# GroupNorm and attention on feature maps: reordered head, a tail by pairs of score tiles, and the permutation of u moved to its reader

## What was changed

The first x is loaded in two halves ahead of the weights, each set of weights has its own semaphore, and the residual loads come later. The variance of x0, the scaling, and the mean, centring and squares of x1 are placed ahead of batch 0; in batch 0 the transposes of tiles 0 to 2 are issued a step later. From batch 2 on, sums and sums of squares are taken over both channel halves in one instruction and reduced by one matmul. The u matmul reads z in natural order; the addition of the bias permutes it. The second half of the last value products is done in four parts: first the columns of score tiles 4 and 5, then those of 6 and 7, each over two halves of the keys; the output of each pair is stored by itself.

```diff
-AHEAD = [("mean", 0), ("var", 0), ("u", 0), ("u", 1)]
-MIDDLE = {0: [("u", 2)], 1: [("u", 3)], 2: [("var", 1), ("v", 0)], 3: [("v", 1)],
+AHEAD = [("mean", 0), ("var", 0), ("u", 0), ("u", 1), ("mean", 1)]
+MIDDLE = {0: [("u", 2)], 1: [("u", 3), ("var", 1)], 2: [("v", 0)], 3: [("v", 1)],
           4: [("v", 2)], 5: [("u", 0)], 6: [("u", 1)], 7: [("mean", 2), ("v", 3)]}
-SLOTS = {"first": {**MIDDLE, 0: [("mean", 1), ("u", 2)]}, "middle": MIDDLE,
+SLOTS = {"first": {0: [], 1: [("var", 1), ("u", 2)], 2: [("u", 3)], 3: [("v", 0)], 4: [("v", 1)],
+                   5: [("u", 0), ("v", 2)], 6: [("u", 1)], 7: [("mean", 2), ("v", 3)]},
+         "middle": MIDDLE,
...
+def pieces(nb):
+    return 2 if isinstance(nb, int) and nb < 2 else 1
+def summed(nb):
+    return 2 * nb + 2 if pieces(nb) == 2 else nb + 3
...
+        def natural(ap):
+            return ap.rearrange("p (i s r) -> p i s r", s=TH, r=Q32)
+        def tiled(ap):
+            return ap.rearrange("p (s i r) -> p i s r", s=TH, r=Q32)
+        def of_pair(ap, m):
+            return ap.rearrange("p (i m x) -> p m i x", i=QUADS, m=2)[:, m]
...
-            sp.dma_start(front[:, 0], x_dram[0]).then_inc(x_in, 16)
-            for h in range(2):
-                sp.dma_start(resid[:, h], x_dram[0, :, :, h * HALF:(h + 1) * HALF]).then_inc(resid_in[h], 16)
-            sp.wait_ge(x_in, 16)
+            for k in range(KC):
+                sp.dma_start(front[:, 0, k], x_dram[0, :, k]).then_inc(x0_in[k], 16)
+            sp.wait_ge(x0_in[0], 16)
+            for k in range(KC):
+                sp.dma_start(bq_sb[:, k:k + 1], b_q.rearrange("(k p a) -> k p a", p=P, a=1)[k]).then_inc(rel_in, 16)
+            sp.dma_start(wv_sb[:], w_v.rearrange("(k p) c -> p k c", p=P)).then_inc(wv_in, 16)
+            sp.wait_ge(x0_in[1], 16)
             sp.dma_start(front[:, 1], x_dram[1]).then_inc(x_in, 16)
+            for k in range(KC):
+                sp.dma_start(bv_sb[:, k:k + 1], b_v.rearrange("(k p a) -> k p a", p=P, a=1)[k]).then_inc(bv_in, 16)
             batch(0, 0, first=True)
...
+            for m in range(2):
+                for c in range(KC):
+                    sp.wait_ge(tail_out, 2 * m + c + 1)
+                    sp.dma_start(of_pair(out_dram[B - 1, :, c, HALF:], m), of_pair(resid[:, 1, c, :], m)).then_inc(stored[1], 16)
...
-                pe.wait_ge(sumsq_done if var else sum_done, (nb + 1) * KC)
+                pe.wait_ge(sumsq_done if var else sum_done, summed(nb))
                 stage_bank(stage_use(b, which, part_of))
-                for k in range(KC):
+                for k in range(pieces(nb)):
                     mm = pe.matmul(bank_of(which, part_of)[:, 0:GROUPS], share[:], part[:, int(var), k, :],
-                                   start=(k == 0), stop=(k == KC - 1))
+                                   start=(k == 0), stop=(k == pieces(nb) - 1))
                 mm.then_inc(stat_mm, 1)
...
-                half = [by_tile(zz[:, z, k, n * HALF:(n + 1) * HALF]) for zz in (z_hi, z_lo) for k in range(KC)]
+                half = [zz[:, z, k, n * HALF:(n + 1) * HALF] for zz in (z_hi, z_lo) for k in range(KC)]
...
+            def tail_product(m, a):
+                q = 2 * m + a
+                if a == 0:
+                    pe.wait_ge(exp_done, B * T - 1 + m)
+                pe.wait_ge(pt_lo_done, B * UNITS - 4 + q + 1)
+                dst = [scores[m][:, c * HALF:c * HALF + HALF // 2] for c in range(KC)]
+                hi, lo = [half[:, q % 2].rearrange("p j (i x) -> p (j i x)", i=QUADS).rearrange("p (j i) -> p j i", j=4)
+                          for half in (pt_hi, pt_lo)]
+                for c in range(KC):
+                    w = slice(c * P, (c + 1) * P)
+                    for j in range(4):
+                        t = 4 * a + j
+                        pe.matmul(dst[c], v_hi[:, t, w], hi[:, j], start=(t == 0), stop=False)
+                        pe.matmul(dst[c], v_hi[:, t, w], lo[:, j], start=False, stop=False)
+                        mm = pe.matmul(dst[c], v_lo[:, t, w], hi[:, j], start=False, stop=(t == T - 1))
+                    if a == 1:
+                        mm.then_inc(tail_mm, 1)
+                if a == 0:
+                    mm.then_inc(pv_done, 1)
...
-            prepare_rest()
-            pe.wait_ge(prep_read, 2)
+            prepare_bias()
+            prepare_v()
+            pe.wait_ge(prep_read, 1)
             u_chunk(0, 0, 0, 0, "ahead")
             u_chunk(0, 0, 0, 1, "ahead")
+            group_stat(0, ("mean", 1), "ahead")
             batch(0, 0, "first")
...
+            for s in range(2):
                 value_product(B, s, "tail")
+            for m in range(2):
+                for a in range(2):
+                    tail_product(m, a)
...
                 act.preload_act_table(ACT.Exp)
+                act.wait_ge(x0_in[0], 16)
+                for tile, src in ((wq_sb, w_q), (wk_sb, w_k)):
+                    act.dma_start(tile[:], src.rearrange("(k p) c -> p k c", p=P)).then_inc(wqk_in, 16)
+                act.dma_start(rel_sb[:, :, 0:H], rel_h.rearrange("a (k p) b h -> p k (a b h)", p=P)).then_inc(rel_in, 16)
+                act.dma_start(rel_sb[:, :, H:], rel_w.rearrange("a (k p) w b -> p k (a w b)", p=P)).then_inc(rel_in, 16)
...
+            def first_batch():
+                for s in range(STEPS):
+                    if s == 7:
+                        turned_high(0, s)
+                    exponent(0, s, True)
+                    normalise(0, s)
+                    if s == 6:
+                        turned_high(0, s)
+                    stage_high(0, s, "first")
+                    if s in (3, 4):
+                        z_high(1, 1, s - 3, True)
+                    if s == 5:
+                        turned_high(0, s)
+                for k in range(KC):
+                    square(2, 0, k)
...
-                    if s == 7 and part_of not in ("late", "last"):
-                        square(b + 2, z, 0)
+                        z_high(b + 1, (z + 1) % 2, s - 3, False)
+                    if s == 7 and part_of == "middle":
+                        for k in range(KC):
+                            square(b + 2, z, k)
...
+            def prepare_r(m, n):
+                dve.wait_ge(prep_read, 3)
+                rows = relq[:, m, H + n * (W // 2):H + (n + 1) * (W // 2)]
+                dve.tensor_tensor(r_bias[:, m, n * HALF:(n + 1) * HALF].rearrange("p (w h) -> p w h", h=H),
+                                  rows.unsqueeze(2).to_broadcast([P, W // 2, H]),
+                                  relh_kb[:, m, :].unsqueeze(1).to_broadcast([P, W // 2, H]), ALU.add).then_inc(prep_read, 1)
+            def sum_x(nb, z, k=None):
+                if k is None or nb > 0:
+                    dve.wait_ge(x_in, nb * 16)
+                else:
+                    dve.wait_ge(x0_in[k], 16)
+                src = whole(front[:, z]) if k is None else front[:, z, k]
+                dve.tensor_reduce(part[:, 0, k or 0, :], grouped_sum_view(src), AX.XY, ALU.add).then_inc(sum_done, 1)
+            def sum_squares(nb, k=None):
+                dve.wait_ge(squared, nb * KC + (KC if k is None else k + 1))
+                src = whole(squares[:]) if k is None else squares[:, k]
+                dve.tensor_reduce(part[:, 1, k or 0, :], grouped_sum_view(src), AX.XY, ALU.add).then_inc(sumsq_done, 1)
...
+                dve.tensor_tensor(tiled(u_sum[:, c % 2, :]), natural(bank_of(("u", c), part_of)[:]),
+                                  natural(r_bias[:, m, n * HALF:(n + 1) * HALF]), ALU.add).then_inc(stage_read, 1)
...
+            def finish_tail(m, c):
+                dve.wait_ge(tail_mm, 2 * m + c + 1)
+                if m == 0 and c == 0:
+                    dve.wait_ge(resid_in[1], B * 16)
+                dst = of_pair(resid[:, 1, c, :], m)
+                dve.scalar_tensor_tensor(out=dst, in0=scores[m][:, c * HALF:c * HALF + HALF // 2].rearrange("p (i x) -> p i x", i=QUADS), scalar=bv_sb[:, c:c + 1],
+                                         in1=dst, op0=ALU.add, op1=ALU.add).then_inc(tail_out, 1)
...
+            def first_batch():
+                for s in range(STEPS):
+                    row_max(0, s)
+                    if s == 7:
+                        turned_low(0, s)
+                    if s in (1, 2, 3):
+
+                        turn(0, s - 1, True)
+                    if s == 0:
+                        sum_squares(1, 0)
+                    invert(0, s)
+                    if s == 0:
+                        sum_squares(1, 1)
+                        prepare_low(1, wvt_lo, wvt_hi, sums[:, 0, :])
+                        for m in range(KC):
+                            prepare_r(m, 1)
+                    if s == 1:
+                        read_var(0, 1, "first")
+                    if s == 4:
+                        z_low(1, 1, 0)
+                    if s == 6:
+                        sum_x(2, 0)
+                    if s == 7:
```

(166 more changed lines are left out.)

60 lines of the change are left out of this document (41 added, 19 removed).

## The program it belongs to

```python
z = group_norm(x, groups=16, eps=1e-5)          # mean and variance of each batch and group: over 256 channels, w, and 2 of h
zf = z.reshape(32, 256, 1024)
q = einsum('oc,bcn->bon', Wq, zf) + bq
k = einsum('oc,bcn->bon', Wk, zf)
v = einsum('oc,bcn->bon', Wv, zf) + bv
rel = (rel_h + rel_w).reshape(256, 1024)
attention = softmax(einsum('bci,bcj->bij', q, k) + einsum('cp,bcj->bpj', rel, q), axis=-1)
out = x + einsum('bcj,bij->bci', v, attention).reshape(x.shape)
```

## Where the time went without the edit

| what | number |
|---|---|
| median of 3 runs | 1857.3 us (1854.95 to 1857.74) |
| the profiled execution, its span | 1858.92 us, 1857.1 us |
| mean granted TensorE clock | 0.989 of full |
| busy: PE / VectorE / ScalarE / GpSimd | 98% / 88% / 60% / 32% |
| PE busy in 0 to 32.1 us, granted clock | 12.5 us, 0.85 |
| PE busy in 32.1 to 95 us, granted clock | 50.95 of 62.9 us, 0.86 |
| PE busy in 95 to 1780 us, granted clock | 1685.0 of 1685 us, 1.00 |
| PE busy in 1830 to 1857.2 us, granted clock | 16.55 of 27.2 us, 0.77 |
| one score matmul (L337, z_lo), mean in 150 to 1780 us | 391 ns |
| one u matmul (L309), mean in 150 to 1780 us | 396 ns |
| u addition on VectorE (L571), mean in 150 to 1780 us | 649 ns |

### Its profile

How to read it: one execution, slowest core, us unless ns; L and a number is a source line. 1 busy time by engine, 2 the same in 40 slices (tenths; PEclk the granted TensorE clock), 3 DMA queues, 4 the chain that set the end, 5 groups by cost and what they waited for, 6 DMA issues and landing times.

```text
span 1857.1 us, 25461 instructions
## 1 busy us (share of the span) xinstructions
PE 1813.1 (98%) x8732; PEld 1524.3 (82%) x8732; DVE 1635.9 (88%) x1690; ACT 1119.3 (60%) x1411; POOL 595.7 (32%) x291
## 2 busy tenths in 40 slices
PE   5799999999999999999999999999999999999997
PEld 4688888888888888888888888888888888888885
DVE  6789998989999898999889999899999889988874
ACT  2566566566566666666666666666666666666653
POOL 2333323333323333323333233333233333233300
PEclk8899999999999999999999999999999999999998
DMA  2345555545545544545544554544554544554453
GB/s 87 91 119 120 136 126 141 139 124 118 141 124 134 149 124 110 148 126 129 150 127 106 145 134 124 145 126 112 141 142 124 139 122 123 132 146 129 109 128 92
DMA packets 119222, 236.07 MB, mean 127 GB/s; under 512 B 11936, under 2 KB 12704, under 8 KB 119200
## 3 DMA queue, kind: packets, MB, share of 16 engines
q1 hardware_dynamic: 117264, 234.92, 49.8%
q10 hardware_dynamic: 1936, 0.85, 0.2%
HBM read 67.96 MB, written 33.55 MB: 55 GB/s over the span
## 4 chain that ended last, share of the span: by engine, by line
PE 95%; DVE 2%; ACT 1%; DMA 1%; POOL 0%; issue 0%; ACTq 0%; SPq 0%; DVEq 0%
PE scores L337 37%; PE sums L359 12%; PE sums L361 12%; PE sums L360 12%; PE stage L320 4%; PE stage L321 3%; PE stage L322 3%; PE stage L308 3%; PE stage L310 3%; PE stage L309 3%; PE stage L292 1%; DVE blocks L600 1%; DMA rel_sb<-in_L_conv_rel_w 1%; ACT probs L458 0%; DVE neg_max L605 0%; ACT probs L463 0%
## 5 line engine op out<-in xcount | busy, mean ns | idle before, releaser
L600 DVE STREAM_TRANSPOSE blocks<-probs 128x1024 f32<-128x1024 f32 x256 | 520.1, 2032 | 101.5 <-ACT probs L463 100.0
L458 ACT ACTIVATE probs<-scores,neg_max 128x1024 f32<-128x1024 f32 x256 | 285.2, 1114 | 235.3 <-DVE neg_max L605 234.6
L722 POOL TENSOR_TENSOR u_lo<-u_sum,u_hi 128x512 fp32r<-128x512 f32 x126 | 163.3, 1296 | 799.9 <-ACT u_hi L432 799.9
L359 PE MATMUL sums<-pt_hi,v_hi 128*128 128x512 f32 x1024 | 399.8, 390 | 8.3 <-DVE resid L616 6.4
L360 PE MATMUL sums<-pt_lo,v_hi 128*128 128x512 f32 x1024 | 399.5, 390 | 0.0
L361 PE MATMUL sums<-pt_hi,v_lo 128*128 128x512 f32 x1024 | 399.4, 390 | 0.0
L590 DVE TENSOR_TENSOR pt_lo<-pt_raw,pt_hi 128x1024 fp32r<-128x1024 f32 x256 | 330.9, 1293 | 37.4 <-ACT pt_hi L452 36.7
L463 ACT ACTIVATE probs<-probs,row_inv 128x1024 f32<-128x1024 f32 x256 | 295.0, 1152 | 74.8 <-DVE row_inv L610 74.8
L605 DVE TENSOR_REDUCE neg_max<-scores 128x1 f32<-128x1024 f32 x256 | 312.2, 1219 | 28.5 <-PE scores L337 25.8
L337 PE MATMUL scores<-z_hi,u_hi 128*128 128x512 f32 x1024 | 321.7, 395 | 2.0 <-DVE u_lo L576 2.0
L337 PE MATMUL scores<-z_lo,u_hi 128*128 128x512 f32 x1024 | 319.1, 392 | 0.0
(11 more groups left out here) (57 smaller groups left out, 2281.6 us busy)
## 6 DMA issues: line engine op xcount, KB each, us to landing
pt_raw<-blocks SPq DMA_DIRECT2D x512, 256.0 KB, 4.7
front<-in_x SPq DMA_DIRECT2D x32, 1024.0 KB, 8.1
resid<-in_x SPq DMA_DIRECT2D x64, 512.0 KB, 5.5
out<-resid SPq DMA_DIRECT2D x63, 512.0 KB, 5.1
out<-resid SPq DMA_DIRECT2D x2, 256.0 KB, 2.1
wq_sb<-in_L_conv_Wq ACTq DMA_DIRECT2D x1, 256.0 KB, 6.1
wk_sb<-in_L_conv_Wk ACTq DMA_DIRECT2D x1, 256.0 KB, 8.0
wv_sb<-in_L_conv_Wv ACTq DMA_DIRECT2D x1, 256.0 KB, 9.5
```

The source lines that it names most:

```text
L359: pe.matmul(sums[:, c, :], v_hi[:, t, w], pt_hi[:, slot, j, :], start=(t == 0), stop=False)
L458: act.activation(probs[:, s % 2, :], scores[s % 2][:], ACT.Exp, bias=neg_max[:, s % 2:s % 2 + 1], accum_out=row_sum[:, s % 2:s % 2 + 1]).t ...
L600: dve.transpose(blocks[:, slot, :, :, at], probs[:, s % 2, :].rearrange("p (t r q) -> p q t r", q=QUADS, r=Q32)).then_inc(turned, 1)
L722: pool.tensor_tensor(u_lo[:, m, at], u_sum[:, c % 2, :], u_hi[:, m, at].bitcast(F32), ALU.subtract).then_inc(u_ready, 1)
```

## Measured

The edit hardly moved the run time (-0.41%).

The changed kernel takes 1848.92 us, the median of five runs (1847.88 to 1850.67), against 1857.3 us, now of five runs too (1854.95 to 1857.74): a ratio of 0.9959, 95% interval 0.9948 to 0.997. It is faster, but by 8.4 us and not by the 31 us forecast.

A forecast was written before the change was run, and what follows sets the result against it. The prediction took TensorE, always busy in the middle, to bound the kernel: 1857.3 - 10.8 (statistics) - 3 (u matmuls) - 10 (head) - 8 (tail) = 1825.5. It predicted 1826 us, 8 times in 10 between 1813 and 1840.

The forecast's parts named there:

- head: Start of the kernel: first score tile read about 6 us sooner, first batch about 4 us more, together 10 us.
- tail: End of the kernel: 6.4 us of idle and some 2.5 us of slow matmuls go, last store about 1; together 8.
- u permutation: u matmuls, 396 ns against 391: natural-order z gives 5 ns x 768, 3 to 4 us; permuting moves to VectorE, which has slack.
- a gain of 10.8 us: Middle batches: one matmul call per GroupNorm statistic instead of two, 60 statistics at 0.18 us each, 10.8 us saved.
- TensorE is busy all the time at the granted clock of 1.00, so there only fewer or shorter matmuls count: Middle, 95 to about 1780 us: TensorE taken as always busy, so only fewer or shorter matmuls save time.
- The matmul saving: Middle batches: four instructions of one statistic hold TensorE 0.36 us, two cost 0.18 us; 10.8 us over 60 statistics.
- The rival: Middle: ScalarE's wait for GpSimd and VectorE's merged sum cost TensorE 1.1 us a batch, 1860 us; slower by over 0.2%: 0.04.
- The store in pieces: Tail: the last store in 256-byte pieces gives back about 1 us of the gain.

## Looking back

### Why the prediction was wrong

**The main cause.** The forecast was 1826 us, the measurement 1848.9. The difference lies in the middle batches, in the merging of the sums over both channel halves, together with the new places of the sums of squares. With the middle batches' statistics put back as they were, and head, tail and u permutation left changed, the kernel took 1831.8 us: what was counted as a gain of 10.8 us costs 17.1 us.

**Wrong: "TensorE is busy all the time at the granted clock of 1.00, so there only fewer or shorter matmuls count".** This is the step that failed. The forecast gave VectorE's longer chain no term. TensorE at 100% said that VectorE kept up, not by how much. VectorE waited for scores only 23.3 us in the 1630 us from 150 to 1780 us, under 1 us a batch; the trace of the kernel before showed that, and the forecast did not use it. The matmul saving is real, even larger than forecast: a statistic holds TensorE 0.14 us instead of 0.36, which is 0.45 us a batch and not 0.36. But a new wait took more than that. In each batch the value matmul stands until VectorE has emptied the PSUM banks, 0.7 us of idle time (19.6 us in 1630), some 0.86 us from matmul start to matmul start. The batch grew from 56.01 to 56.28 us. Undoing the u permutation alone, which makes TensorE's matmuls longer, did not make the changed kernel slower (1845.5 us): its own work no longer set the pace.

**Why two half sums were cheaper than one.** A half sum has a duration of 1.2 us, the merged one 2.26 to 2.28. From start to start VectorE spends 1.13 us on a half that runs straight on and 2.18 to 2.19 us on the merged sum, so a merge saves it under 0.1 us. But one half stood in a gap that is there anyway: VectorE waits up to 1.3 us for ScalarE's normalisation ahead of the transpose. A merged sum overruns that by about 1 us. The other half stood at the end of a step, while ScalarE wrote u_hi and pt_hi, the high parts of u and of the turned probabilities. Without it VectorE waits 0.52 us for pt_hi, and the subtraction that makes their low part, pt_lo, runs beside GpSimd's and takes 1.47 us instead of 1.21. Such overlaps rose from two to four in a batch. In the middle batches the waits for pt_hi rose from 21.7 to 90.2 us, those for scores fell from 23.3 to 0. No run separates the longer waits from the overlaps. The Trainium skill, Perfetto Trace Analysis, section Optimizing Scalar/DVE Operations, states that larger operations can improve throughput "if the engine is saturated", and that breaking instructions up may let work finish sooner where VectorE causes bubbles on others without being saturated. These runs agree with the second: at 88% busy, VectorE did better with the pieces.

**The two sides of the merge.** With only the mean merged, 1834.0 us; with only the squares' side changed, 1842.1 us; with both, 1848.9 us; with neither, 1831.8 us. The first cost is small: there VectorE's waits for scores went from 13.7 us to 0, so slack absorbed part of it, and the second change no longer finds that slack. With only the squares' side changed TensorE no longer waited for the banks to be emptied, but 5.4 us in all for the mean's second half sum. The squares' side holds the merged sum, its slot and ScalarE's second square at the end of step 7, where ScalarE waits 0.77 us for GpSimd. In a kernel with the merged sum of squares moved to the end of step 1 (1871.3 us), putting that square back gained 4.5 us (1866.8 us). How the 10.3 us of the side divide in the changed kernel itself wasn't tried.

**The rival.** The forecast had named, with little weight, that ScalarE's wait for GpSimd and VectorE's merged sum would delay the transposes and cost TensorE 1.1 us a batch. That is near what happened: a delay on VectorE and ScalarE reaches TensorE, though through the addition that empties the banks, and at 0.7 us of waiting a batch. The central figure held nothing of it, and that is where it belonged.

**The u permutation, forecast at 3 to 4 us and free on VectorE: too small.** Free on VectorE it was: the addition takes 648 ns after and 649 before. But the gain where TensorE sets the pace is 0.32 us a batch. With the statistics as before a batch takes 55.69 us instead of 56.01, and the stretch between two row maxima that both traces have takes 1716.6 us instead of 1726.3, 9.8 us less. Half of it was forecast, though only at 5 ns a matmul: the 24 u matmuls of a batch start 226.8 ns apart instead of 233.2, which gives 0.16 us. The other half was not: the score tile right behind a u chunk had started slowly too, its matmuls 230.1 ns apart in the mean instead of 226.7. In the kernel with the permutation undone both came back. That kernel changes VectorE's addition as well, so that the strided view is the cause is likely and not shown by itself. In the changed kernel none of this gain is collected, as VectorE and ScalarE set the pace there.

**Head, 10 us forecast, 9.3 measured to the first row maximum of batch 1.** The total is right by luck, as its parts were off: the first score tile came 8.5 us sooner instead of 6, and the first batch gained 0.8 us instead of 4. In batch 0 TensorE still waits 4.9 and 2.2 us for the low parts of batch 1's z.

**Tail, 8 us forecast, 8.5 measured.** The parts of score tiles 4 and 5 filled the gap while the last transfers landed. The clock did not stay up throughout, as the forecast had it: it was 0.59 between 1828 and 1832 us, after a wait of 2.2 us, and 1.00 from 1832 to 1840.8 us, where before the last products began at half clock for some 5.7 us. This differs from trace to trace. With the u permutation undone the tail is the same and so is the wait of 2.2 us, but the clock stayed at 1.00, and the stretch behind the last row maximum took 25.3 us instead of 26.8. Of the seven traces with this tail, four have a granted clock of 1.00 after 1780 us and take 25.2 to 25.3 us there; three have 0.97 or 0.98 and take 26.7 to 26.8. The store in pieces, forecast to give back about 1 us of the gain, cost nothing that shows: from the end of the last addition to the end of the span it is 2.5 us, and it was 2.7 before.

### What to carry to other kernels

An engine that is 100% busy sets the pace only as long as the others keep up; read how long the next engine waits for it per round before crediting a saving, because that slack also bounds what may be done to that engine. Before merging two instructions, look at what each half covers: an instruction that stands in a wait is free, and the merged one has to fit one wait or pay. A cut on the busiest engine and a delay on the second one have to be tested apart, since here their sum hid both. Count TensorE's time from matmul start to matmul start: busy time at 100% hid both a hold's first part and the slow tiles behind the u matmuls.

### What the runs showed of the hardware

In the middle batches VectorE's subtraction of two 128x1024 SBUF tiles (pt_lo) took 1.19 to 1.24 us alone. In the changed kernel it took 1.46 to 1.49 us each time that GpSimd's 128x512 subtraction ran in its first 0.4 us. A start 1.43 us behind GpSimd's instead of 0.90 us was enough to avoid it. The Trainium skill, GPSIMD Engine Reference, section Specifications, states that GpSimd's SBUF interfaces are shared with VectorE, with contention for instructions with two SBUF inputs; by that rule, the trace agrees, at some 0.25 us for each overlap.

A reduction of 128x2048 had a duration of 2.26 to 2.28 us where two of 128x1024 had 1.20 to 1.21 each. From start to start, where the next instruction followed at once, it was 2.18 to 2.19 us against 1.13 us each, so a merge saves under 0.1 us of VectorE; that was all it had to offer here against a wait of 0.52 us.

A 128x512 matmul at full clock whose moving operand is read in runs of 32 elements started 233 ns before the next, a contiguous one 227 ns. The score tile right behind a chunk of strided ones lost 0.04 us as well.
